# Transformer block with routed experts on one core: a new order of the work, row scaling on GpSimd, joint register loads, fewer filler products

### Which function is being tuned?

```python
def reference(x, ...):
    # attention 1: 16 query heads, 4 key/value heads, head size 8
    q, k, v = x @ w_q, x @ w_k, x @ w_v
    q, k = rope(rms_norm(q)), rope(rms_norm(k))
    s = 50 * tanh(q @ k.T / sqrt(8) / 50)             # causal mask
    x = layernorm(x + softmax(s) @ v @ w_o)
    x0 = x
    # attention 2: 16 heads, no mask, with biases
    h = layernorm(x, ln1_g, ln1_b)
    q, k, v = h @ wq + bq, h @ wk + bk, h @ wv + bv
    x = x + softmax(q @ k.T / sqrt(8)) @ v @ wo + bo
    # experts: each token goes to one of 8
    h2 = layernorm(x, ln2_g, ln2_b)
    e = argmax(h2 @ gate_w + gate_b)
    y = relu(h2 @ w1[e] + b1[e]) @ w2[e] + b2[e]      # 128 -> 512 -> 128
    return layernorm(x0 + x + y)
```

### What was edited?

1. All ranks in `ORDER` are replaced by others. The list of `w_fill` is shortened to 88 ranks, all up to 306: the 121 filler products behind the first two batches are left out.
2. `f_ln`, which scales the rows of the second layer norm, moves from VectorE to GpSimd. It now adds the negated mean (`minus3`, a new small step in `f_pow`) and multiplies, where it subtracted the mean and multiplied.
3. From slot 23 on, SyncE, TensorE and ScalarE load the numbers of four slots into registers at once, where each slot had a load of its own.

```diff
+FOUR = 4
 ORDER = {
-    "a_add": (41, 100, 212, 289, 393, 551, 669, 780, 906, 1045, 1168, 1294, 1436, 1534, 1721, 1831),
...
-    "a_xT": (23, 79, 152, 241, 299, 420, 538, 745, 802, 908, 1097, 1191, 1337, 1440, 1606, 1720),
+    "a_xT": (3, 19, 45, 117, 276, 344, 447, 583, 700, 820, 943, 1086, 1184, 1323, 1491, 1595),
...
-    "b_sc0": (131, 187, 274, 402, 521, 653, 742, 868, 983, 1142, 1279, 1410, 1560, 1642, 1785, 1936),
+    "b_sc0": (57, 109, 182, 321, 438, 568, 647, 766, 888, 1034, 1163, 1290, 1443, 1517, 1664, 1817),
...
-    "e_sc0": (378, 491, 619, 759, 886, 1012, 1119, 1250, 1380, 1515, 1693, 1846, 1955, 2082, 2189, 2295),
+    "e_sc0": (302, 406, 528, 661, 790, 913, 1010, 1140, 1260, 1392, 1580, 1725, 1840, 1960, 2078, 2174),
...
-    "f_scatter": (672, 715, 844, 1118, 1153, 1300, 1319, 1404, 1659, 1926, 1911, 1989, 2225, 2245, 2327, 2398),
+    "f_scatter": (596, 745, 812, 989, 1042, 1165, 1222, 1298, 1500, 1826, 1823, 1877, 2046, 2179, 2212, 2292),
...
-    "w_fill": (1, 2, 3, 4, 5, 6, 7, 8, 9, 10, 11, 12, 13, 14, 15, 16, 17, 18, 19, 20, 21, 22, 25, 26, 27, 28, 29, 30,
...
-        1052, 1053, 1073, 1074, 1175, 1176, 1177, 1178, 1179, 1301, 1302, 1354, 1355, 1356, 1357, 2003, 2604, 2605,
-        2606),
+        "w_fill": (1, 4, 5, 6, 7, 8, 9, 12, 13, 14, 16, 18, 23, 24, 25, 26, 27, 28, 29, 30, 32, 34, 35, 37, 38, 39,
+        41, 49, 53, 58, 59, 60, 68, 69, 73, 74, 75, 76, 78, 79, 82, 83, 85, 86, 94, 96, 97, 110, 111, 112, 114, 130,
+        133, 134, 139, 140, 143, 144, 154, 155, 186, 197, 206, 209, 214, 215, 218, 220, 222, 226, 228, 229, 231, 232,
+        234, 236, 238, 247, 253, 255, 257, 259, 273, 275, 295, 300, 305, 306),
 }
...
+        def load_slots(engine, which, s, top):
+
+            s -= (s - JOINED) % FOUR
+            _, values = nc.values_load_multi_w_load_instructions(
+                slots[0:1, which, s:s + FOUR], engines=[engine], min_val=0, max_val=top,
+                skip_runtime_bounds_check_because="the plan clamps the expert, and sums of tile counts bound the row")
+            return dict(zip(range(s, s + FOUR), values))
...
             def g_row(s):
...
-                at = sp.value_load(slots[0:1, 1, s:s + 1], min_val=0, max_val=ROWS - P)
+                if s < JOINED:
+                    at = sp.value_load(slots[0:1, 1, s:s + 1], min_val=0, max_val=ROWS - P)
+                else:
+                    if s not in row_of:
+                        row_of.update(load_slots(mybir.EngineType.SP, 1, s, ROWS - P))
+                    at = row_of.pop(s)
...
             def g_w(s):
...
-                e = sp.value_load(slots[0:1, 0, s:s + 1], min_val=0, max_val=E - 1)
+                if s < JOINED:
+                    e = sp.value_load(slots[0:1, 0, s:s + 1], min_val=0, max_val=E - 1)
+                else:
+                    if s not in up_of:
+                        up_of.update(load_slots(mybir.EngineType.SP, 0, s, E - 1))
+                    e = up_of.pop(s)
...
-                if s >= JOINED:
-                    expert_of[s] = pe.value_load(slots[0:1, 0, s:s + 1], min_val=0, max_val=E - 1)
+                if s >= JOINED and s not in expert_of:
+                    expert_of.update(load_slots(mybir.EngineType.PE, 0, s, E - 1))
...
-                if s >= JOINED:
-                    expert_of[s] = act.value_load(slots[0:1, 0, s:s + 1], min_val=0, max_val=E - 1)
+                if s >= JOINED and s not in expert_of:
+                    expert_of.update(load_slots(mybir.EngineType.Activation, 0, s, E - 1))
...
-            def f_ln(n):
-                dve.wait_ge(f_p.sem, f_p.upto(n, "rstd"))
-                if n >= 2:
-                    wait_turn(dve, rows_out[n % 2], n - 2, 2, 16 * T)
-                norm(lambda t: row[:, n % 2, t, 0:D], r2[:, n % 2], mv3, rl3).then_inc(row_v.sem, 1)
...
             def f_pow(n):
                 pool.wait_ge(f_v.sem, f_v.upto(n, "mv"))
                 nc.gpsimd.tensor_scalar(ve3[:], mv3[:, :, 1], EPS, None, ALU.add).then_inc(f_p.sem, 1)
+                nc.gpsimd.tensor_scalar(minus3[:], mv3[:, :, 0], -1.0, 0.0, ALU.mult, ALU.add).then_inc(f_p.sem, 1)
...
+            def f_ln(n):
+                pool.wait_ge(f_p.sem, f_p.upto(n, "rstd"))
+                if n >= 2:
+                    wait_turn(pool, rows_out[n % 2], n - 2, 2, 16 * T)
+                for t in range(T):
+                    last = nc.gpsimd.tensor_scalar(row[:, n % 2, t, 0:D], r2[:, n % 2, t, :], minus3[:, t:t + 1], rl3[:, t:t + 1],
+                                                   ALU.add, ALU.mult)
+                last.then_inc(row_p.sem, 1)
```

More of the change, by code:

```diff
@@ L135 @@
[L135 to L140, removed]
@@ L296 @@
-    "p_parts": (482,),
-    "p_plan": (1409, 1983, 2325, 2395),
-    "p_rows": (617,),
-    "p_scale": (195,),
-    "p_turn": (252,),
-    "q_pad0": (2214,),
-    "q_pad1": (2220,),
-    "q_pad2": (2234,),
-    "q_pad3": (2240,),
-    "q_pad4": (2246,),
-    "q_pad5": (2252,),
-    "q_pad6": (2260,),
-    "q_pad7": (2276,),
-    "w_fill": (1, 2, 3, 4, 5, 6, 7, 8, 9, 10, 11, 12, 13, 14, 15, 16, 17, 18, 19, 20, 21, 22, 25, 26, 27, 28, 29, 30,
[9 rows of a table removed]
+    "a_add": (31, 48, 147, 233, 337, 477, 587, 693, 804, 960, 1105, 1195, 1326, 1418, 1590, 1734),
@@ new lines @@
+    "a_kT": (55, 103, 171, 319, 425, 533, 643, 746, 871, 1016, 1134, 1268, 1416, 1511, 1649, 1790),
+    "a_kTc": (56, 108, 177, 320, 428, 542, 646, 752, 877, 1018, 1139, 1284, 1417, 1516, 1652, 1791),
+    "a_load": (217, 2, 15, 33, 166, 288, 433, 536, 631, 742, 923, 1058, 1121, 1239, 1373, 1481),
+    "a_pow": (126, 225, 325, 469, 586, 701, 801, 949, 1106, 1219, 1364, 1429, 1620, 1740),
+    "a_qT": (52, 98, 170, 307, 402, 500, 622, 734, 867, 1007, 1124, 1249, 1400, 1473, 1648, 1760),
+    "a_qTc": (54, 99, 172, 318, 409, 517, 634, 737, 876, 1013, 1130, 1252, 1407, 1486, 1651, 1780),
@@ new lines @@
+    "a_qkv": (11, 36, 105, 187, 294, 411, 538, 656, 774, 896, 1026, 1150, 1278, 1387, 1539, 1671),
+    "a_red": (20, 50, 123, 201, 315, 437, 551, 683, 794, 920, 1045, 1179, 1321, 1408, 1592, 1688),
+    "a_root": (40, 63),
+    "a_rope": (22, 46, 124, 202, 312, 422, 560, 676, 800, 926, 1048, 1167, 1311, 1406, 1554, 1686),
+    "a_split": (42, 89, 150, 240, 346, 478, 588, 711, 836, 977, 1111, 1232, 1393, 1446, 1622, 1745),
+    "a_sq": (17, 44, 113, 193, 299, 421, 540, 660, 781, 909, 1035, 1157, 1295, 1394, 1548, 1672),
@@ new lines @@
+    "a_stack": (47, 91, 158, 269, 368, 486, 606, 728, 852, 987, 1123, 1234, 1399, 1466, 1625, 1748),
+    "a_xT": (3, 19, 45, 117, 276, 344, 447, 583, 700, 820, 943, 1086, 1184, 1323, 1491, 1595),
+    "a_xTc": (10, 21, 51, 122, 286, 374, 472, 584, 704, 854, 964, 1090, 1192, 1327, 1504, 1602),
[22 rows of a table added]
+    "c_mo": (159, 251, 354, 463, 608, 723, 838, 973, 1133, 1247, 1402, 1470, 1639, 1771, 1938, 2015),
+    "c_o": (132, 211, 296, 449, 574, 699, 808, 930, 1073, 1190, 1312, 1414, 1573, 1709, 1889, 1988),
@@ new lines @@
+    "c_oT": (138, 223, 298, 452, 585, 702, 816, 940, 1085, 1200, 1320, 1424, 1578, 1716, 1893, 1998),
+    "c_oTc": (142, 230, 304, 455, 589, 708, 824, 948, 1087, 1208, 1331, 1437, 1581, 1719, 1895, 1999),
+    "c_ob": (128, 204, 293, 444, 562, 686, 797, 919, 1056, 1187, 1308, 1409, 1561, 1703, 1882, 1981),
+    "c_pow": (174, 254, 383, 479, 616, 739, 868, 983, 1142, 1255, 1419, 1501, 1643, 1799, 1957, 2047),
[4 rows of a table added]
+    "c_r": (152, 249, 331, 461, 604, 717, 832, 967, 1096, 1225, 1370, 1468, 1593, 1747, 1914, 2010),
@@ new lines @@
+    "c_sum": (125, 196, 287, 429, 556, 682, 792, 915, 1046, 1185, 1304, 1396, 1556, 1694, 1879, 1977),
+    "c_x1": (221, 339, 413, 487, 677, 847, 970, 1099, 1254, 1397, 1497, 1599, 1792, 1860, 2045, 2217),
+    "c_y": (148, 243, 316, 459, 599, 714, 826, 959, 1092, 1224, 1347, 1444, 1591, 1744, 1901, 2003),
+    "d_b0": (180, 282, 394, 525, 640, 753, 883, 1008, 1143, 1266, 1434, 1528, 1661, 1805, 1959, 2058),
+    "d_b1": (183, 291, 401, 527, 657, 765, 895, 1022, 1148, 1271, 1435, 1529, 1677, 1813, 1961, 2070),
@@ new lines @@
+    "d_hi": (185, 301, 408, 549, 668, 773, 898, 1025, 1151, 1274, 1441, 1549, 1679, 1815, 1965, 2072),
+    "d_kT": (203, 329, 439, 564, 687, 810, 933, 1053, 1174, 1317, 1458, 1586, 1698, 1856, 1976, 2102),
+    "d_kTc": (207, 334, 446, 571, 695, 815, 936, 1059, 1177, 1319, 1465, 1600, 1704, 1864, 1983, 2105),
+    "d_lo": (191, 310, 412, 550, 671, 775, 904, 1032, 1156, 1279, 1445, 1569, 1683, 1832, 1966, 2077),
+    "d_m": (297, 398, 518, 650, 788, 903, 1006, 1138, 1250, 1391, 1577, 1720, 1838, 1947, 2064, 2168),
@@ new lines @@
+    "d_mT": (290, 392, 513, 645, 776, 893, 1000, 1126, 1246, 1385, 1560, 1705, 1819, 1941, 2053, 2163),
+    "d_mTc": (292, 396, 514, 649, 780, 899, 1003, 1132, 1248, 1389, 1563, 1708, 1821, 1943, 2055, 2164),
[16 rows of a table added]
+    "d_nm": (284, 389, 511, 642, 770, 890, 999, 1122, 1237, 1379, 1550, 1701, 1811, 1936, 2052, 2159),
```

(106 more changed lines are left out.)

95 lines of the change are left out of this document (removed), and 127 rows, old and new, of the table ORDER.

### What does the profiler show before the change?

The page is one execution under the profiler, slowest core; times in us unless marked ns, Lnnn a source line. Parts: engine busy times, 40 slices in busy tenths (PEclk is TensorE's granted clock), DMA queues, the critical chain, the costliest instruction groups (busy, mean ns, idle before and its releaser), DMA issues.

```text
span 560.4 us, 15315 instructions
## 1 busy us (share of the span) xinstructions
PE 493.4 (88%) x5313; PEld 302.6 (54%) x5313; DVE 444.1 (79%) x1185; ACT 405.2 (72%) x566; POOL 329.0 (59%) x617
## 2 busy tenths in 40 slices
PE   3988799898999899999998999998999998988981
PEld 2754444445445454546444556565655565677881
DVE  0737968998898799898987999999999887674542
ACT  1297858887997888979897899796887373635650
POOL 4257643547666454764764757747765264375654
PEclk9999889999999899999998999999999999999986
DMA  5802000000100000100113320000133059367540
GB/s 133 257 2 79 11 2 1 12 1 19 46 2 30 2 11 3 39 13 11 40 33 95 90 85 21 17 7 6 41 110 94 7 172 320 114 192 195 148 126 13
DMA packets 32915, 36.44 MB, mean 65 GB/s; under 512 B 8338, under 2 KB 24888, under 8 KB 32712
## 3 DMA queue, kind: packets, MB, share of 16 engines
q1 hardware_dynamic: 28796, 27.71, 17.2%
q0 software_dynamic: 2784, 6.43, 3.3%
q10 hardware_dynamic: 1260, 1.32, 0.8%
HBM read 22.51 MB, written 13.23 MB: 64 GB/s over the span
## 4 chain that ended last, share of the span: by engine, by line
PE 39%; DVE 24%; issue 11%; ACT 11%; DMA 6%; POOL 5%; SPq 3%; POOLq 0%; DVEq 0%; ACTq 0%
DVE mx L1379 9%; PE out L933 8%; ACT p L1075 4%; PE ring_s L919 4%; PE ring_s L901 3%; PE out L818 3%; ACT p L1129 3%; ACT p L1081 3%; PE ring_p L757 2%; PE ring_p L1037 2%; DMA qs<-mT 2%; PE ring_p L872 2%; PE ring_s L805 2%; PE ring_p L770 1%; DMA t_row<-routed_rows 1%
## 5 line engine op out<-in xcount | busy, mean ns | idle before, releaser
L1379 DVE TENSOR_REDUCE mx<-ring_s 128x4 f32<-128x1024 f32 x128 | 153.9, 1218 | 16.8 <-PE ring_s L901 15.4
L1129 ACT ACTIVATE p<-ring_s 128x1024 f32<-128x1024 f32 x128 | 126.9, 1031 | 26.1 <-PE ring_s L919 25.3
L1620 POOL TENSOR_SCALAR_AFFINE_SELECT p<-p 128x512 f32<-128x512 f32 (+1 forms) x96 | 75.2, 797 | 61.8 <-ACT p L1081 61.3
L1075 ACT ACTIVATE p<-ring_s 128x1024 f32<-128x1024 f32 x96 | 97.0, 1028 | 14.1 <-PE ring_s L805 13.6
L1081 ACT ACTIVATE p<-p 128x2048 f32<-128x2048 f32 x64 | 94.5, 1489 | 0.3
L933 PE MATMUL out<-p,v 128*32 128x256 f32 x1024 | 69.7, 396 | 1.6 <-DVE rb L1441 0.9
L901 PE MATMUL ring_s<-kc,qs 32*128 32x256 f16 x512 | 48.2, 278 | 8.8 <-DVE mx L1379 3.7
L1691 POOL DMA_INDIRECT out<-t_y,t_row x39 | 40.4, 1035 | 26.2 <-DVE t_y L1545 17.1
L1624 POOL TENSOR_SCALAR stack<-stack 128x256 f16<-128x256 f16 (+2 forms) x80 | 29.2, 386 | 40.0 <-DVE stack L1256 22.5
L919 PE MATMUL ring_s<-qs,kc 32*128 32x256 f16 x512 | 45.4, 272 | 5.8 <-DMA qs<-mT 2.2
L1037 PE MATMUL ring_p<-w_down,t_midT 128*128 x312 | 45.0, 289 | 0.0
(11 more groups left out here) (210 smaller groups left out, 1029.6 us busy)
## 6 DMA issues: line engine op xcount, KB each, us to landing
w_up<-in_L_ffn_w SPq DMA_DIRECT2D x39, 256.0 KB, 2.9
routed_rows<-padrow SPq DMA_DIRECT2D x8, 660.0 KB
t_row<-routed_rows SPq DMA_DIRECT2D x39, 132.0 KB, 2.4
xs<-in_L_attn_x SPq DMA_DIRECT2D x16, 128.0 KB, 2.2
pick_bits<-in_c_pick SPq DMA_DIRECT2D x1, 1024.0 KB, 6.5
routed_rows<-padrow SPq DMA_DIRECT2D x7, 132.0 KB, 2.1
out<-t_y,t_row POOLq DMA_INDIRECT x39, 2.8
routed_rows<-row,pos POOLq DMA_INDIRECT x32
```

Of the source, the lines that this page charges most:

```text
L1075: nc.scalar.activation(p1[:, u], bank(f"b_sc{u}", n)[:], ACT.Tanh, scale=float(ISQ / CAP)).then_inc(b_s.sem, 1)
L1129: nc.scalar.activation(p2[:, u], bank(f"e_sc{u}", n)[:], ACT.Exp, scale=float(ISQ)).then_inc(e_s.sem, 1)
L1379: nc.vector.tensor_reduce(mx2[:, t, 2 * pair:2 * pair + 2, 2 * k:2 * k + 2], bank(f"d_mx{j}", n)[:].rearrange("p (z g s) -> p z g s", z=2, ...
L1620: nc.gpsimd.affine_select(out=w, in_=w, compare_op=ALU.is_ge, fill=0.0, base=0, pattern=[[0, w.shape[1]], [1, P]], channel_multiplier=-1). ...
```

### What were the times without the change?

| | |
|---|---|
| time, median of 3 runs | 567.4 us |
| time of the profiled execution | 562.17 us |
| span of the profiled execution | 560.4 us |
| mean granted TensorE clock | 0.974 |
| TensorE (PE) busy | 493.4 us, 88% |
| VectorE (DVE) busy | 444.1 us, 79% |
| ScalarE (ACT) busy | 405.2 us, 72% |
| GpSimd (POOL) busy | 329.0 us, 59% |
| chain that ended last, by engine | PE 39%, DVE 24%, issue 11%, ACT 11%, DMA 6%, POOL 5%, SPq 3% |

### Faster or slower?

Faster: a run takes 3.1% less time than it did.

Beside runs of the kernel before, the changed kernel took 549.1 us, the median of four runs (548.63 to 551.2), against 566.47 us; the ratio is 0.9686, with a 95% interval of 0.9633 to 0.9739. Three later groups of runs gave 546.2, 545.3 and 546.2 us for it, with ratios of 0.967, 0.973 and 0.971. The gain is 17 us, 3%, where 9 were forecast from 567.4 us. Executions over 1.5% above the fastest of their kernel, all at a lower clock, are left out of the ratios.

What follows compares the result with a forecast made beforehand. TensorE, with the most work (493 of 560 us busy), was taken to bind, VectorE second. 567.4 - 2 - 3 - 2 - 5 = 555.4, plus 2.6 added back, gave 558 us, 8 times in 10 between 548 and 571.

Steps and rivals of the forecast that it cites:

- Row scaling and order, 2 us: Middle: moving 12.2 us of row scaling to GpSimd relieves only the second engine; with the new order 2 us gained.
- Fillers, 3 us at the start and 2 us later: Start: 29 fillers ahead of first scores, not 103, gain 3 us; some 40 behind the first 80 us gain 2 us.
- Joint loads, 5 us: Last 60 us: one register load for four slots from slot 23 shortens SyncE's part of the chain, 5 us gained.
- 2.6 us added back for waits that come back elsewhere: Whole kernel: waits reappear elsewhere when an order is rewritten, so 2.6 us were added to the summed time.
- The way to the other side: First batches: fewer fillers halve the clock for some 20 us, adding some 17 us, about 574 us; slower 0.18.

### Why the prediction had the direction right and the size wrong

**The main cause.** The gain of 17 us (ratio 0.969, interval 0.963 to 0.974) comes from the row scaling on GpSimd, the joint loads and the fewer fillers, and only on top of the new order. Taken one after the other:

| kernel | time, us | ratio to before, interval |
|---|---|---|
| before, beside these | 563.4, 563.0 | 1 |
| new order alone (209 fillers, single loads, row scaling on VectorE) | 563.2 | 0.997, 0.993 to 1.001 |
| and row scaling on GpSimd, joint loads | 555.0 | 0.982, 0.975 to 0.989 |
| and 121 fillers fewer: the changed kernel | 546.2 | 0.967, 0.961 to 0.974 |

So the order alone brings nothing, row scaling and joint loads together 8 us, and fewer fillers 9 us. In the old order the same kinds of edit together took 578.6 us, 3% more (1.030): the row scaling alone 8 us more, 61 late fillers left out about 7 us more, the joint loads alone 2 us less. Undone in the changed kernel, row scaling back on VectorE at a fitting rank cost 10 us (556.2 against 546.2), single loads about 4 us (not clear of noise), 121 fillers put back 9 us. That is 23 us for a gain of 17, so they also overlap.

Alone the new order brings nothing because its tail loses what the middle gains: in the trace with the order alone the first routed load comes 6.7 us earlier than before, and the stretch from the last scatter to the end is 4.8 us longer (66.9 for 62.1).

**The step that failed: each part was priced on the profile of the old order, and the prices were added.** The sum was 2 us for the row scaling and the new order, 3 us for fewer fillers at the start, 2 us for later fillers, 5 us for the joint loads, less 2.6 added back. Item by item:

- *Row scaling and order, 2 us.* This term was too small. It measured 10 us when undone in the changed kernel; added to the new order with all fillers it is worth 4 to 6, by an estimate from the 8 us above less 2 to 4 for the joint loads. Whether this or the fillers' term is the largest error depends on which is added first. The argument was that TensorE binds (39.09 of 40 us busy in a middle stretch) and VectorE, with 37.43, is only second, so that 12 us less of it bring little. In the new order VectorE's time counted in full: 8.6 us more of the same operations on VectorE, with nothing else moved, cost 12 us (557.2 against 545.3), of which some 4 go with a lower clock by the estimate below. A busy share of 98% beside one of 94% does not say which one binds: from 120 to 480 us of the trace of before, VectorE's maxima waited 12.6 us for TensorE's scores, and TensorE's weight loads for the next scores 10.1 us for the maxima, so the two take turns. That GpSimd, at 59% busy, would have room was as little a fact: 14.3 us more work there cost 14 us (559.1 against 545.3, again with some 4 by the clock), and the same move in the old order made it 8 us slower (571.8 against 563.8, some 5 of them by the clock; there its ranks were those written for VectorE).
- *Fillers, 3 us at the start and 2 us later.* Together 5 us for the 121 that are left out; they measured 9 us in the new order. Of the 121, 74 stood ahead of the first scores (103 before, 29 after), so they did not all stand behind the first two batches, as the description of the change has it. The first scores gained less than the 3 us: they come at 25.7, 24.6, 24.3 and 23.8 us in four traces of the changed kernel, where it was 25.9. The reason given, that the fillers fill waits which stay, was right: in the trace with 25.7 TensorE then waits 4.0 us for the second load of `x`. Its real work is slower there too: four QKV products of 192 columns take 1.49 us in all four traces, with few fillers ahead of them, and took 0.82 us before, behind 22 and 8 fillers. The window's clock row does not show this: it is 1.00 in one of the four.
- *Joint loads, 5 us.* Right for the tail. They shorten the stretch from the last scatter to the end by 4 to 5 us, from 62.1 to 57.5 us in the old order and from 65.6 to 61.5 us in the new; of the whole time 2 us came in the old order and about 4 in the new, neither clear of noise. The reason given, that TensorE binds next and has room, is not shown. When the last eight row loads no longer had to wait for output transfers (SyncE's waits for them fell from 6.9 to 2.4 us), the last load was issued only 1 us earlier and the time stayed at 547.8 against 546.2 us. The chain of that stretch goes through GpSimd's transfers and power operations for 17 to 37% of its length in the traces of the changed kernel, with 15 to 22% issue.
- *2.6 us added back for waits that come back elsewhere.* There was no row for this. A wait did come back, the 4.8 us of the new order's tail, but the order's gain in the middle outweighed it.

**The way to the other side, a falling clock with fewer fillers,** was the right mechanism for the wrong kernel. In the old order, leaving 61 late fillers out made the time 1.2% longer at a mean clock of 0.958 (0.973 before). With the last 121 out and the other parts changed the mean of four executions was 0.923; there the 88 that stayed all ran in the first 23 us, which was not tested apart. In the new order the mean clock does not follow the number of fillers: 0.972 with 209, 0.973 with 88 over 18 executions, 0.971 with one. So leaving them out saves TensorE's time there (16 us of products, 9 us of the kernel's time) and costs no clock. The Trainium skill's page "TensorE: Matmul & The Clock Gate", section "Loop structure matters more than you think", says that whether products stay at full clock is decided by the loop nest; the traces agree for the stretch from 40 to 80 us, with 1.00 in the new order alone and 0.91 in the old, both with 209 fillers.

The clock also goes with most of the spread between executions of one and the same kernel. Over the 63 executions of before, the span rises by 0.69 us for each us of (1 - clock) x span, and by 0.61 within the kernels taken together. By this estimate the old order with the other three parts, whose (1 - clock) x span was 44 us where that of before was 15, owes some 18 us to its clock (29 x 0.61), and would be 3 us faster than before at an equal one. The runs with more VectorE or GpSimd work (20.5 and 20.8 us, beside 13.5) owe it some 4 of their 12 and 14 us, and the row scaling moved alone in the old order (23.1 beside 15.1) some 5 of its 8. Before and after differ by 16 us of span (561.8 and 545.5 us in the mean) at equal clock, so their difference is not the clock's.

**What stays open.** 14 us more work on GpSimd cost 14 us, but 8 us less of it (347.1 to 339.0 us busy) gained nothing: 548.6 us. A likely reading, not tested, is that the new order was fitted to these durations, so that a longer step upsets it and a shorter one only leaves a hole. Which of the new ranks make the difference before 290 us was not taken apart either, nor the 8 us of row scaling and joint loads in the new order with all fillers. The fillers put back for these runs stood where the old order had them by their neighbours; other places could cost less.

### What carries over to other kernels?

When a static order over in-order queues is changed together with the work in it, the parts must not be priced one by one on the old profile: here row scaling on GpSimd, joint loads and fewer fillers (though not at the same places) made the old order 3% slower and the new one 3% faster. Where several engines are over 90% busy and hand small tiles to each other, count time taken from any of them as worth up to its full length, whichever is busiest, and read the mean clock of every variant beside its time. Test filler products again in each new order, and compare landmarks (first scatter, first load, last scatter, end) and not only ends, since here a tail that was 4 us shorter was hidden by one that had grown 3.5. Take a landmark from more than one trace: the first scores of one kernel came at 23.8 to 25.7 us.

### What was not expected of the hardware?

- The mean granted clock varies between executions of one kernel (0.964 to 0.981 for four of the changed kernel, at 551.6 to 544.7 us), so that here much of the scatter goes with the clock.
- Two operations more per batch on an engine that is 64% busy cost their whole length, 14 us; some 4 of these go with a clock of 0.963 for 0.975, by the estimate above.
- In the new order the mean clock was 0.971 to 0.973 with 1, 88 or 209 filler products; in the old it fell from 0.973 to 0.958 with 61 of 209 left out.
- One joint register load of four numbers takes 0.87 to 1.11 us on SyncE's queue. With single loads SyncE issued a transfer about every 1.2 us, with joint ones about every 0.6 us inside a group of four.
